# A four-layer graph network on one core: the same operations, issued in another order on every engine

## What was changed

No operation is added or taken away. Some of the pre and post work moves to another slot, and the blocks of every engine are issued in another order.

```diff
-PRE_IN = 1
-PRE_OFF = 1
+PRE_IN = 2
+PRE_OFF = 0
-PRE_NORM = 1
+PRE_NORM = 2
-PRE_V_BN = 13
-PRE_LN = 16
-PRE_LN_POW = 17
-PRE_X1 = 17
-PRE_X1_HI = 17
-PRE_X1_LO = 18
+PRE_V_BN = 12
+PRE_LN = 15
+PRE_LN_POW = 16
+PRE_X1 = 16
+PRE_X1_HI = 16
+PRE_X1_LO = 17
-PRE_DINV = 12
-POST_V2 = 0
+PRE_DINV = 13
+POST_V2 = -1
-POST_LN4 = 20
-POST_LN4_POW = 22
-POST_OUT = 24
+POST_LN4 = 19
+POST_LN4_POW = 25
+POST_OUT = 25
```

The part of the diff in which ScalarE's copies of x3T and VectorE's agg_lo move:

```diff
@@ scalar
-                for q, g in due(b, t, POST_X3T, -1):
-                    ge(act, x3T_ps, G * q + g + 1)
-                    ge(act, conv_ps, G * q + g - 1)
-                    act.activation(x3T[:, g % 2], p_a[:, :], ACT.Copy, bias=1.0).then_inc(x3T_ready, 1)
...
                 if live(b):
                     ge(act, gates_ps, 4 * (S * b + t) + 3)
                     act.activation(p_zg[t % 2][:, :], p_zg[t % 2][:, :], ACT.Sigmoid, bias=bias_rz[:, 1:2],
...
+                for q, g in due(b, t, POST_X3T, -1):
+                    ge(act, x3T_ps, G * q + g + 1)
+                    ge(act, conv_ps, G * q + g - 1)
+                    act.activation(x3T[:, g % 2], p_a[:, :], ACT.Copy, bias=1.0).then_inc(x3T_ready, 1)
@@ vector
-                for m, u in following(b, t):
-                    ge(dve, agg_hi_ready, S * m + u + 1)
-                    dve.tensor_tensor(agg_lo[:, u % 2], p_agg[:, :], agg_hi[:, u % 2], ALU.subtract)\
-                        .then_inc(agg_lo_ready, 1)
...
                     dve.tensor_tensor(h_st[:, u % G], p_zg[u % 2][:, :], c_s[:, u % 2], ALU.add).then_inc(h_done, 1)
...
+                if t >= S - G and live(b + 1):
+
+                    g = t - (S - G)
+                    ge(dve, agg_ps, S * b + t + 1)
+                    ge(dve, adj_loaded[g], 16 * (b + 2))
+                    dve.tensor_scalar(linked[:, g], adj_in[:, g].rearrange("p c j -> p (c j)"), 0.0, None,
+                                      ALU.not_equal).then_inc(linked_ready, 1)
+                for m, u in following(b, t):
+                    ge(dve, agg_hi_ready, S * m + u + 1)
+                    dve.tensor_tensor(agg_lo[:, u % 2], p_agg[:, :], agg_hi[:, u % 2], ALU.subtract)\
+                        .then_inc(agg_lo_ready, 1)
```

More of the change, by code:

```diff
@@ L382, in slot @@
             def slot(b, t):
+                if t >= S - G - 1 and t < S - 1 and live(b + 2):
+                    g = t - (S - G - 1)
+                    at, read = counts((b + 2) * BG + C * g, G * (b + 1) + g + 1)
+                    ge(sp, v1_done, read)
+                    load_x(at, g)
+                for m, u in earlier(b, t, 1):
+                    if u < SN:
+                        split, = counts(SN * m + u + 1)
+                        ge(sp, s_set_act, SET_MASK)
+                        ge(sp, hl_ready, split)
+                        sp.dma_start_transpose(n_st[:, u % G].rearrange("p s c d -> p (s c) d"),
+                                               hs_st[:, u % G].rearrange("p s w -> p (s w)")).then_inc(n_turned[u % G], 16)
+                if t >= S - G:
+                    g = t - (S - G)
+                    if live(b):
+                        read, there = counts(G * (b - 1) + g + 1, 16 * (b + 1))
+                        ge(sp, conv_ps, read)
+                        ge(sp, adjT_mid_in[g], there)
+                        sp.dma_start(adjT_post[:, g], adjT_mid[:, g]).then_inc(adjT_post_in[g], 16)
+                if t >= S - G:
+                    g = t - (S - G)
+                    if live(b + 2):
+                        at, read = counts((b + 2) * BG + C * g, G * (b + 1) + g + 1)
+                        ge(sp, linked_ready, read)
+                        load_adj(at, g)
+                    if live(b + 1):
+                        moved, there = counts(16 * (b + 1), G * (b + 1) + g + 1)
+                        ge(sp, adjT_post_in[g], moved)
+                        ge(sp, adjT_ready, there)
+                        sp.dma_start(adjT_mid[:, g], adjT_pre[:, g]).then_inc(adjT_mid_in[g], 16)
                 for q, g in due(b, t, POST_OUT + 1, -1):
@@ L396, in slot @@
                         sp.dma_start(x1_post[:, g], x1_pre[:, g]).then_inc(x1_post_in[g], 16)
[L397 to L426, removed]
             run(sp, slot)
@@ L451, in slot @@
                     ln_pool(pool, ln1, ln1_step, LN_STEPS, p, g, ln1_pow, ln1_ready)
[L452 to L459, removed]
+                for p, g in due(b, t, PRE_NORM, 1):
                     part = slice(C * g, C * g + C)
[L461 to L464, removed]
+                    ge(pool, art_max, G * p + g + 1)
+                    pool.tensor_tensor(art[:, 1, part], art[:, 0, part], half16[:, 0, part], ALU.pow).then_inc(art_norm, 1)
                 for q, g in due(b, t, POST_LN3_POW, -1):
@@ L499, in slot @@
                         .then_inc(ln2_ready, 1)
[L500 to L503, removed]
+                for q, g in due(b, t, POST_LN4_POW, -1):
+                    ln_pool(pool, ln4, ln4_step, LN_STEPS, q, g, ln4_pow, ln4_ready)
+                for p, g in due(b, t, PRE_X1_LO, 1):
+                    ge(pool, n_first_hi, G * p + g + 1)
+                    pool.tensor_tensor(n_first[:, g, 1], x1_pre[:, g], n_first[:, g, 0], ALU.subtract)\
+                        .then_inc(n_first_lo, 1)
+                for p, g in due(b, t, PRE_XT, 1):
+                    ge(pool, art_step, ART_STEPS * (p + 1))
+                    ge(pool, sup_ps, G * p + g - 1)
+                    pool.tensor_tensor(x_tan[:, g % 2], x_in[:, g], columns(tan_scale, g), ALU.mult)\
+                        .then_inc(x_tan_ready, 1)
                 for p, g in due(b, t, PRE_BALL_NORM, 1):
@@ L508, in slot @@
                         .then_inc(ball_norm, 1)
-                for p, g in due(b, t, PRE_NORM, 1):
-                    part = slice(C * g, C * g + C)
-                    ge(pool, art_max, G * p + g + 1)
-                    pool.tensor_tensor(art[:, 1, part], art[:, 0, part], half16[:, 0, part], ALU.pow).then_inc(art_norm, 1)
+                for p, g in due(b, t, PRE_OFF, 1):
+                    ge(pool, adj_loaded[g], 16 * (p + 1))
+                    ge(pool, degree_done, G * p + g - 1)
+                    pool.tensor_tensor(adj_off[:, g % 2], adj_in[:, g], graphs(offdiag), ALU.mult)\
+                        .then_inc(adj_off_done, 1)
+                for p, g in due(b, t, PRE_DINV, 1):
+                    part = slice(C * g, C * g + C)
+                    ge(pool, degree_done, G * p + g + 1)
+                    ge(pool, dinv_mid_done, p)
+                    pool.tensor_tensor(dinv_pre[:, part], degree[:, part], half16[:, 1, part], ALU.pow)\
+                        .then_inc(dinv_pre_done, 1)
+                for p, g in due(b, t, PRE_X1T_LO, 1):
+                    ge(pool, hh_first_ready, G * p + g + 1)
+                    pool.tensor_tensor(hl_first[:, g], h_first[:, g], hh_first[:, g], ALU.subtract)\
+                        .then_inc(hl_first_ready, 1)
                 for m, u in earlier(b, t, 1):
@@ L579, in slot @@
                     act.activation(hh_first[:, g], p_a[:, :], ACT.Copy).then_inc(hh_first_ready, 1)
[L580 to L583, removed]
+                for p, g in due(b, t, PRE_X1, 1):
+                    ge(act, ln1_ready, G * p + g + 1)
+                    ge(act, x1_post_in[g], 16 * p)
+                    apply(x1_pre, v1, ln1, g, x1_ready)
+                for q, g in due(b, t, POST_X2, -1):
+                    ge(act, ln2_ready, G * q + g + 1)
+                    apply(res, res, ln2, g, x2_ready, LN2_SCALE, LN2_SHIFT)
+                for p, g in due(b, t, PRE_SQ, 1):
+                    ge(act, x_loaded[g], 16 * (p + 1))
+                    ge(act, sumsq_done, G * p + g)
+                    for c in range(C):
+                        last = act.activation(act_junk[:, c], x_in[:, g, c], ACT.Square, accum_out=col(sumsq, g, c))
+                    last.then_inc(sumsq_done, 1)
                 for p, g in due(b, t, PRE_IN, 1):
@@ L615, in slot @@
                         .then_inc(cand_ready, 1)
+                for p in due_batch(b, t, PRE_BALL, 1):
+                    ge(act, ball_norm, G * (p + 1))
+                    act.activation(ball[:, 2], ball[:, 1], ACT.Tanh).then_inc(ball_tanh, 1)
+                for p, g in due(b, t, PRE_X1_HI, 1):
+                    ge(act, x1_ready, G * p + g + 1)
+                    act.activation(n_first[:, g, 0], x1_pre[:, g], ACT.Copy).then_inc(n_first_hi, 1)
                 for q, g in due(b, t, POST_X3, -1):
@@ L618, in slot @@
                     apply(res, res, ln3, g, x3_ready)
[L619 to L629, removed]
-                    act.activation(n_first[:, g, 0], x1_pre[:, g], ACT.Copy).then_inc(n_first_hi, 1)
+                for p in due_batch(b, t, PRE_ART_LN, 1):
+                    ge(act, art_step, ART_STEPS * p + 7)
+                    act.activation(art[:, 11], art[:, 7], ACT.Ln).then_inc(art_ln_done, 1)
                 for p, g in due(b, t, PRE_SUPSQ, 1):
```

(89 more changed lines are left out.)

142 lines of the change are left out of this document (39 added, 103 removed).

## What the kernel has to compute

```python
x = _layernorm(x + _L0_gnn_ref(x, adj))           # tangent map, adj @ x, exp map, projection
x = _layernorm(x + _L1_gnn_ref(x, adj, nodemask, ...))
x = _layernorm(x + _L2_gnn_ref(x, adj, W, b))     # D^-1/2 adj D^-1/2 (x W^T + b)
x = _layernorm(x + _L3_gnn_ref(x, adj, ...))      # x + relu(adj @ LN(x) @ W_rel + b + LN(x) @ W_root)

def _L1_gnn_ref(x, adj, mask, weight, w_ih, w_hh, b_ih, b_hh):   # five GRU steps
    A = (adj != 0).astype(x.dtype)
    h = x
    for l in range(weight.shape[0]):
        m = jnp.einsum('bnd,de->bne', h, weight[l])
        agg = jnp.einsum('bij,bid->bjd', A, m)
        h = _gru_cell(agg, h, w_ih, w_hh, b_ih, b_hh)
    return h * mask[..., None]
```

## The kernel as it stood

| of the profiled execution | value |
|---|---|
| its own time | 1209.35 us |
| span | 1207.3 us |
| PE (TensorE) busy | 995.2 us (82%) |
| DVE (VectorE) busy | 901.5 us (75%) |
| ACT (ScalarE) busy | 888.8 us (74%) |
| POOL (GpSimd) busy | 782.6 us (65%) |
| mean granted TensorE clock | 0.951 |
| z sigmoids, 160, first and last start | 72.7 to 1127.5 us |

### Its profile

How to read it: one execution, slowest core, us unless ns; L and a number is a source line. 1 busy time by engine, 2 the same in 40 slices (tenths; PEclk the granted TensorE clock), 3 DMA queues, 4 the chain that set the end, 5 groups by cost and what they waited for, 6 DMA issues and landing times.

```text
span 1207.3 us, 21364 instructions
## 1 busy us (share of the span) xinstructions
PE 995.2 (82%) x6252; PEld 604.0 (50%) x6252; DVE 901.5 (75%) x2390; ACT 888.8 (74%) x2001; POOL 782.6 (65%) x875
## 2 busy tenths in 40 slices
PE   3378888899889898898979898898988898999554
PEld 2244444456445464465545564465545564556343
DVE  3536588777888778886888787887889778885834
ACT  4487778886878778887879778887868778767242
POOL 3475667775786758866587757867577756745331
PEclk9689999999999999999999999999989999999767
DMA  4123242322324242322414232322414221422101
GB/s 107 48 74 81 44 131 62 80 40 58 122 51 100 36 122 60 99 52 49 135 27 114 44 104 72 92 60 50 138 27 109 41 61 53 107 53 51 55 9 35
DMA packets 204341, 86.18 MB, mean 71 GB/s; under 512 B 140625, under 2 KB 191953, under 8 KB 204241
## 3 DMA queue, kind: packets, MB, share of 16 engines
q1 hardware_dynamic: 204240, 85.10, 28.5%
HBM read 17.90 MB, written 8.39 MB: 22 GB/s over the span
## 4 chain that ended last, share of the span: by engine, by line
PE 31%; DVE 21%; ACT 20%; issue 14%; POOL 13%; DMA 1%; SPq 0%; POOLq 0%; DVEq 0%; ACTq 0%
DVE p_n L726 3%; ACT c_s L614 3%; PE p_n L955 3%; POOL ln L336 3%; ACT r_s L560 2%; POOL d_s L449 2%; DVE st L705 2%; ACT x_pre L553 2%; PE p_n L956 2%; PE p_n L959 2%; ACT res L553 2%; PE p_a L889 2%; DVE v L845 2%; DVE p_z L744 2%; PE p_a L1055 2%
## 5 line engine op out<-in xcount | busy, mean ns | idle before, releaser
L516 POOL TENSOR_TENSOR hs_st<-h_st,hs_st 128x512 f16<-128x512 f32 x128 | 150.2, 1173 | 241.4 <-ACT hs_st L610 241.3
L726 DVE SCALAR_TENSOR_TENSOR p_n<-p_n,bias_hn,r_s 128x512 f32<-128x512 f32 x160 | 121.0, 756 | 127.0 <-ACT r_s L560 117.6
L449 POOL TENSOR_TENSOR d_s<-h_st,c_s 128x512 f32<-128x512 f32 x128 | 163.8, 1279 | 50.6 <-ACT c_s L614 50.6
L955 PE MATMUL p_n<-agg_hi,v_hi 128*128 128x512 f16 x160 | 63.0, 394 | 117.5 <-DVE p_n L726 117.0
L605 ACT ACTIVATE p_z<-p_z,bias_rz,down 128x512 f32<-128x512 f32 x160 | 118.7, 742 | 20.2 <-PE p_z L959 19.7
L560 ACT ACTIVATE r_s<-p_r,bias_rz,down 128x512 f32<-128x512 f32 x160 | 123.2, 770 | 6.2 <-PE p_r L959 3.4
L614 ACT ACTIVATE c_s<-p_n,bi,down 128x512 f32<-128x512 f32 x160 | 122.9, 768 | 0.0
L553 ACT ACTIVATE res<-res,ln 128x128 f32<-128x128 f32 x256 | 105.0, 488 | 23.2 <-POOL ln L498 15.0
L734 DVE TENSOR_TENSOR agg_lo<-p_agg,agg_hi 128x512 f16<-128x512 f32 x160 | 109.0, 681 | 9.3 <-ACT agg_hi L564 9.0
L748 DVE TENSOR_TENSOR h_st<-p_z,c_s 128x512 f32<-128x512 f32 x160 | 110.6, 692 | 5.5
L610 ACT ACTIVATE hs_st<-h_st 128x512 f16<-128x512 f32 x128 | 80.3, 627 | 46.3 <-DVE h_st L748 46.2
(11 more groups left out here) (209 smaller groups left out, 3087.3 us busy)
## 6 DMA issues: line engine op xcount, KB each, us to landing
x_in<-in_x_dram SPq DMA_DIRECT2D x32, 256.0 KB, 3.9
adj_in<-in_adj_dram SPq DMA_DIRECT2D x32, 256.0 KB, 3.0
adjT_mid<-adjT_pre SPq DMA_DIRECT2D x32, 256.0 KB, 3.1
x_post<-x_pre SPq DMA_DIRECT2D x32, 256.0 KB, 2.5
adjT_post<-adjT_mid SPq DMA_DIRECT2D x32, 256.0 KB, 3.1
out_dram<-v SPq DMA_DIRECT2D x32, 256.0 KB, 2.3
n_st<-hs_st SPq DMA_TRANSPOSE x128, 3.1
res<-in_L_gnn_weight_dram SPq DMA_DIRECT2D x1, 320.0 KB, 5.2
```

The lines of the kernel that those rows point to most:

```text
L449: pool.tensor_tensor(d_s[:, u % 2], h_old[:, u % G], c_s[:, u % 2], ALU.subtract).then_inc(d_ready, 1)
L516: pool.tensor_tensor(hs_st[:, u % G, 1], h_st[:, u % G], hs_st[:, u % G, 0], ALU.subtract)\
L726: dve.scalar_tensor_tensor(out=p_n[t % 2][:, :], in0=p_n[t % 2][:, :], scalar=bias_hn[:, 0:1], in1=r_s[:, t % 2], op0=ALU.add, op1=ALU.mul ...
L955: pe.matmul(bank[:, :], hi, xh, start=start, stop=False, skip_group_check=onto)
```

## Timing with the edit

| | before | after |
|---|---|---|
| median, four runs each | 1206.49 us | 1146.77 us |
| lowest to highest | 1204.8 to 1211.01 us | 1146.49 to 1148.78 us |
| span of the profiled execution | 1207.3 us | 1144.7 us |
| PE, DVE, ACT, POOL busy | 995.2, 901.5, 888.8, 782.6 us | 984.3, 915.4, 894.1, 784.6 us |
| mean granted TensorE clock | 0.951 | 0.959 |

The account below looks back on a forecast made before the run. No engine was taken as full; each slot is a loop through the engines, so only idle time could be gained. Minus 59 us for ScalarE's waits and plus 22 us for agg_lo gave about minus 37 us: 1170 us, range 1120 to 1215 us.

Parts of the forecast that it names:

- The step that one half of the 118 us comes back: ScalarE's waits for TensorE's x3T and adj transposes, 118 us, go away; half counted as gain, minus 59 us.
- The step that agg_lo behind h costs 22 us: TensorE waits for VectorE's agg_lo behind h and linked, 0.7 us a slot in 32 slots, plus 22 us.
- The feared case: TensorE waits for agg_lo before the next r gate: VectorE needs 3.3 us, TensorE's matmuls fill 1.7 us.
- The prediction's other side: agg_lo late in every slot, 0.4 us for 160 and 1.6 us for 32: 115 us against 59, near 1250 us.

## Afterwards

### Why the prediction was right, and where it was not

**The outcome.** The kernel went from 1206.49 to 1146.77 us, 5.0% faster, with busy times that moved by 14 us at most. The prediction gave 1170 us, a range of 1120 to 1215 us and a chance of 0.75 for faster. The time lies in the range and the direction was right; of the 60 us it gave 37, and its two terms were both off. That the time lies in the range is partly luck: the range is 95 us wide, and one term was too large a gain by some 25 us while the other was a cost of 22 us where the runs showed a gain of about that size.

**The main cause** is idle time of ScalarE that closed a loop through all engines in some slots. ScalarE copied the transposes of adj and of x3 ahead of the z sigmoid, while TensorE made them behind the last matmuls of n, and these need ScalarE's r sigmoid and VectorE's product first. ScalarE idled 55.0 and 67.3 us for the two, and z, tanh and 1.2 us of squares came behind. Moving three blocks in the kernel before (adj transposes ahead of z and one slot later, squares into the gap, x3T copy behind z and hs_st) and nothing else brought it from 1208.5 to 1171.3 us (ratio 0.9686, 0.9658 to 0.9714): 37 of the 60 us. The second cause is VectorE's order: with h behind agg_lo again, the kernel after is 22 us slower (20 us by the ratios), though the same move in the kernel before gave 1 to 3 us, not clear of the noise.

**The step that one half of the 118 us comes back.** The prediction took the waits of ScalarE for the transposes of x3 and adj, 118 us, and counted half of them as gain. The mechanism was right, the size too large. Before, the waits for transposes were 122.3 us; after, they are 4.1 us. But moving the adj transposes alone brought 14.5 us for 55.0 us of waits, and moving the x3T copy alone 19.9 us for 67.3 us: 34 us where the prediction put 59. Between a quarter and a third of a removed wait came back. The rest turned mostly into a wait of ScalarE for h, which was 46.2 us before, 85.5 us with the adj transposes and 74.1 us with the x3T copy moved alone: with the adj transposes alone moved, a wait of 1.73 us became one of 1.21 us before hs_st, and with all three blocks moved ScalarE waited 102.4 us for h.

**The step that agg_lo behind h costs 22 us.** The prediction held that TensorE would wait for agg_lo where VectorE makes it behind h and, in four slots of a batch, behind linked. This failed in its sign. Putting agg_lo ahead of h again in the kernel after made it 22 us slower (1168.7 us). The prediction saw who waits for agg_lo, and not who waits for h: hs_st and tanh on ScalarE, which waited 109.3 us for h in that run and 65.0 us in the kernel after. Its estimate of the delay was a comparison of 3.3 us of VectorE with 1.7 us of matmuls, counted from the end of the product. That holds only where TensorE stands ready at that point; in the slots with linked it did so at most twice after the change. Those slots are 28 and not 32, as the first four instances of linked come before the first slot, and linked mostly took 0.70 us there and not 1.22 us. In one of them, the product ended 1.8 us before TensorE had got through the matmuls of the last layer and z, so agg_lo was there in time (timeline of after; first the product, then linked and agg_lo, then the matmul that needs agg_lo):

```profile
684.21 0.76 DVE L728 SCALAR_TENSOR_TENSOR p_n<-p_n,bias_hn,r_s 128x512 f32<-128x512 f32 x1 [0.40 <-ACT r_s L560]
...
686.21 0.70 DVE L747 TENSOR_SCALAR linked<-adj_in 128x512 f16<-128x512 f32 x1
...
686.77 0.38 PE L955 MATMUL p_n<-agg_hi,v_hi 128*128 128x512 f16 x1
686.83 0.68 DVE L751 TENSOR_TENSOR agg_lo<-p_agg,agg_hi 128x512 f16<-128x512 f32 x1
...
688.50 0.38 PE L959 MATMUL p_r<-agg_lo,v_hi 128*128 128x512 f16 x1
```

agg_lo is done at 687.51 us and wanted at 688.50 us. In the whole trace TensorE's matmul waited 3.0 us for it; its weight load waited 33.1 us, behind matmuls that still ran. The feared case is real elsewhere: when h was put first in the kernel before, with the norms left between the product and h, TensorE waited 24.9 us for agg_lo, and h first brought at most 3 us. The prediction's other side, agg_lo late in every slot, did not come either; its 115 us counted the 32 slots with linked twice (128 x 0.4 and 32 x 1.6 are 102 us, which is what 1250 us fits).

**What the prediction did not name.** It left out the squares, which alone brought 10 us, and took no view on the slots that moved. Of these, the end of the first layer one slot earlier is a loss: undone alone in the kernel after, the time is 1137.1 us, 10 us better than the change. Nor did it name the granted clock, which goes with some 8 of the 60 us.

**What stays open.** With the three blocks moved and h ahead of agg_lo the kernel before is at 1168 us; the kernel after without the shifted norm is at 1137 us. These 31 us belong to the other blocks and shifts, and no run splits them. The traces point to the norms of layers two and four, off the way between product, h and agg_lo: 24.9 us of waits for agg_lo against 3.0 us. Gains of order are not additive, as at most 3 us and 22 us for the same move in the two kernels show.

### What to carry to other kernels

In a pipeline where every engine works in a fixed order, look for a block that stands early on its reader and late on its writer: the reader's idle time then carries the whole loop. Moving it gives back only the part that the next engine in the loop allows (here 26% to 30% of the wait alone), so move the writer, the reader and what feeds the next wait together, and lay independent work (here 1.2 us of squares) into the gap rather than behind the loop. Judge an instruction that moves back by who waits for the one that moves ahead, and test shifts of slots one by one: here the end of the first layer one slot earlier cost 10 us.

### What the runs showed of the hardware

VectorE's operation linked (128x512, fp32 to fp16, one input in SBUF) has no fixed duration. In the trace of before it took 412 to 1220 ns, with a median of 422 ns; the prediction summed with one that happened to take 1.22 us. The long ones overlap a GpSimd operation. That one started at 595.73 us and ended at 596.95 us, beside this one on GpSimd (start us, duration us):

```profile
595.51 1.16 POOL L502 TENSOR_TENSOR hl_first<-h_first,hh_first 128x512 f16<-128x512 f32 x1
```

It ended at 596.67 us, 0.28 us ahead of linked; seven other times the same pair gives 1.21 or 1.22 us. After the change linked mostly starts 0.74 us behind such a GpSimd operation of 1.16 us and takes 0.70 us, so it again ends 0.28 us behind it; the median is 701 ns. The Trainium skill (SBUF — State Buffer, section "Who interferes with whom") says that GpSimd and a VectorE instruction in a mode with two ports, or one with two inputs in SBUF against a GpSimd instruction that reads SBUF, can block each other for a whole instruction. The trace agrees for GpSimd's operations on 128x512: the end of linked follows the end of the one that started first, however long the overlap. It does not for small ones: after the change, a linked that started 0.50 us behind a GpSimd operation on 128x4, shown as 1.29 us long, still took 418 ns. The small norm operations of VectorE were held up too: in one slot of the kernel before with three blocks moved and h first, a subtraction and an addition on 128x16 took 0.93 and 1.15 us while GpSimd ran two 128x512 operations from 578.83 to 581.16 us, and such an operation takes 0.17 us elsewhere. So the order on GpSimd sets durations on VectorE, and a single sample of a duration is a poor term in a sum.
